# Moving one transpose behind the first chain, swapping two PSUM banks, and unsplitting a layer norm

### What does this kernel compute?

```python
xz = einsum('btd,ed->bte', x, Win)            # 1024 -> 4096
xi, z = split(xz, 2)
lam = exp(-8 * softplus(omega) * sigmoid(xi @ Wl.T + bl))
v   = xi @ Wv.T + bv                          # 2048 x 2048
def step(h, (x_t, v_t, lam_t)):
    Qh = h - 2.0 * v_t * ((v_t . h) / (v_t . v_t))
    return lam_t * Qh + (1.0 - lam_t) * x_t
h  = scan(step, xi[:, 0], ...)
a  = (silu(z) * h) @ Wout.T                   # 2048 -> 1024
y1 = layernorm(x + a)
y2 = layernorm(y1 + quantise(y1) @ (ternary - 1).T + bias)
```

### What does the change do?

Three edits. The transpose of `XG` into bank 5 and its copy to `XGT` stood ahead of `pump(7)`; they now stand after the first `dhg`, just ahead of their one reader. In `chain`, the squarings now write bank 7 and the transposes bank 4, the other way round than before; `gamma_bcast` still uses bank 7, and the matmul that reads `XGT` bank 4. The first layer norm no longer takes its row sum and sum of squares in two halves that are then added; it takes each over all 1024 columns, as the second one did already.

```diff
         drain[7] = t_xg
         drain[4] = t_S
-        t_xgt = r.do("tensor", lambda e: e.transpose(pb[5][:, 0:128], XG[:, :],
-                                                     IDE[:, :]),
-                     waits=(t_xg, t_u0, t_k1), inc="pe")
-        fill[5] = t_xgt
-        t_xgt = r.do("scalar", lambda e: e.activation(
-            XGT[:, :], pb[5][:, 0:128], AF.Copy), waits=(t_xgt,), inc="ac")
-        drain[5] = t_xgt
         drain[6] = t_S1
         pump(7)
...
             t_tp = r.do("tensor", lambda e, i=sbuf_S: e.transpose(
-                pb[7][:, 0:128], i[:, :], IDE[:, :]),
-                waits=(t_Ssrc, drain.get(7)), inc="pe")
+                pb[4][:, 0:128], i[:, :], IDE[:, :]),
+                waits=(t_Ssrc, drain.get(4)), inc="pe")
...
-                t_sq = mm(pb[4][:, 0:128], cs[:, :], pcur[:, :], True, True,
-                          waits=(prev_p, prev_s, drain.get(4)), inc="pe")
+                t_sq = mm(pb[7][:, 0:128], cs[:, :], pcur[:, :], True, True,
+                          waits=(prev_p, prev_s, drain.get(7)), inc="pe")
...
         t_st2, t_g20, t_h0, t_tmp0 = dhg(0, t_gbe0, sti0, t_state)
         t_g2c[0] = t_g20
+        t_xgt = r.do("tensor", lambda e: e.transpose(pb[5][:, 0:128], XG[:, :],
+                                                     IDE[:, :]),
+                     waits=(t_xg, t_u0, t_k1, drain.get(5)), inc="pe")
+        fill[5] = t_xgt
+        t_xgt = r.do("scalar", lambda e: e.activation(
+            XGT[:, :], pb[5][:, 0:128], AF.Copy), waits=(t_xgt,), inc="ac")
+        drain[5] = t_xgt
         t_mvx = mm(pb[4][:, 0:1], XGT[:, :], ub0[:, :], True, True,
                    waits=(t_xgt, t_g0, drain.get(4)), inc="pe")
...
-        def ln(r1s, outs, wv, wa, slot, wv0=None):
+        def ln(r1s, outs, wv, wa, slot):
...
+            t_sm = r.do("vector", lambda e, i=r1s, o=su: e.reduce_sum(o, i, X),
+                        waits=wv, inc="dv")
+            t_sq = r.do("scalar", lambda e, i=r1s, o=outs, q=sq: e.activation(
+                o, i, AF.Square, accum_out=q), waits=wv + wa, inc="ac")
...
-            t_y1[tc] = ln(r1s, y1s, (t_r1h[1],), split_done["stage"], 2 * tc,
-                          wv0=(t_r1h[0],))
+            t_y1[tc] = ln(r1s, y1s, (t_r1,), split_done["stage"], 2 * tc)
```

More of the change, by code:

```diff
@@ L129, in build @@
     RSC = sb("RSC", [128, 1], F32)
-    STT = sb("STT", [128, 28], F32)
+    STT = sb("STT", [128, 20], F32)
     BFN = sb("BFN", [128, D], F32)
@@ L676, in chain @@
             t_tp = r.do("tensor", lambda e, i=sbuf_S: e.transpose(
-                pb[7][:, 0:128], i[:, :], IDE[:, :]),
-                waits=(t_Ssrc, drain.get(7)), inc="pe")
-            fill[7] = t_tp
+                pb[4][:, 0:128], i[:, :], IDE[:, :]),
+                waits=(t_Ssrc, drain.get(4)), inc="pe")
+            fill[4] = t_tp
             t_st_ = r.do("scalar", lambda e: e.activation(
-                STA[:, :], pb[7][:, 0:128], AF.Copy),
+                STA[:, :], pb[4][:, 0:128], AF.Copy),
                 waits=(t_tp,), inc="ac")
-            drain[7] = t_st_
+            drain[4] = t_st_
             cs = STA
@@ L701, in chain @@
                 nxt_s = STB if cs is STA else STA
-                t_sq = mm(pb[4][:, 0:128], cs[:, :], pcur[:, :], True, True,
-                          waits=(prev_p, prev_s, drain.get(4)), inc="pe")
-                fill[4] = t_sq
+                t_sq = mm(pb[7][:, 0:128], cs[:, :], pcur[:, :], True, True,
+                          waits=(prev_p, prev_s, drain.get(7)), inc="pe")
+                fill[7] = t_sq
                 t_ep = r.do("scalar", lambda e, o=nxt_p: e.activation(
-                    o[:, :], pb[4][:, 0:128], AF.Copy),
[L707 to L714, removed]
+                    o[:, :], pb[7][:, 0:128], AF.Copy),
+                    waits=(t_sq,), inc="ac")
+                drain[7] = t_ep
+                t_tp = r.do("tensor", lambda e, i=nxt_p: e.transpose(
+                    pb[4][:, 0:128], i[:, :], IDE[:, :]),
+                    waits=(t_ep, drain.get(4)), inc="pe")
+                fill[4] = t_tp
+                t_es = r.do("scalar", lambda e, o=nxt_s: e.activation(
+                    o[:, :], pb[4][:, 0:128], AF.Copy),
                     waits=(t_tp,), inc="ac")
-                drain[7] = t_es
+                drain[4] = t_es
                 pcur, cs = nxt_p, nxt_s
@@ L912, in build @@
             ksl[2] = ksl[3] = woout[2]
-        def ln(r1s, outs, wv, wa, slot, wv0=None):
[L915 to L940, removed]
+        def ln(r1s, outs, wv, wa, slot):
+            c = slot * 5
+            su, sq, mn, vr, rs_ = (STT[:, c + i:c + i + 1] for i in range(5))
+            t_sm = r.do("vector", lambda e, i=r1s, o=su: e.reduce_sum(o, i, X),
+                        waits=wv, inc="dv")
+            t_sq = r.do("scalar", lambda e, i=r1s, o=outs, q=sq: e.activation(
+                o, i, AF.Square, accum_out=q), waits=wv + wa, inc="ac")
             t_mn = r.do("vector", lambda e, i=su, o=mn: e.tensor_scalar_mul(
@@ L958, in build @@
         t_y1 = [None] * (TT // 128)
-        t_r1h = [None, None]
         txq_l = [None] * (TT // 128)
@@ L978, in build @@
                 drain[bank] = t_r1
-                t_r1h[dg] = t_r1
-            t_y1[tc] = ln(r1s, y1s, (t_r1h[1],), split_done["stage"], 2 * tc,
-                          wv0=(t_r1h[0],))
+            t_y1[tc] = ln(r1s, y1s, (t_r1,), split_done["stage"], 2 * tc)
             scr = XFM[:, xfo + tc * D:xfo + (tc + 1) * D]
```

### What does the profiler show before the change?

One profiled execution on the slowest core, in us unless ns is written; L12 is line 12 of the kernel. 1 busy time (PEld: TensorE's weight loads), 2 busy tenths in 40 slices (PEclk: granted clock), 3 DMA queues, 4 the chain that ended last, 5 costly groups with the idle time before them and its releaser, 6 DMA issues.

```text
span 3999.0 us, 53289 instructions; the slowest of 8 cores (3956.8 to 3999.0 us)
## 1 busy us (share of the span) xinstructions
PE 3262.0 (82%) x20764; PEld 2567.0 (64%) x20764; DVE 1270.5 (32%) x2396; ACT 568.6 (14%) x1486; POOL 220.2 (6%) x164
## 2 busy tenths in 40 slices
PE   4866568657997899888997899888997899789965
PEld 3644457325885488756885588656885588657852
DVE  1023542423243205232333306222333306221553
ACT  0001001002201112112201211102201220111211
POOL 0000000100002000010002000010002000110020
PEclk9977779768998899988998999988998899889968
DMA  4455542234532365234632465234533454245602
GB/s 140 143 174 168 171 137 75 92 105 145 199 119 85 121 203 188 74 121 153 192 115 84 133 206 169 84 126 148 200 106 100 153 184 144 84 137 169 201 22 84
DMA packets 171370, 545.29 MB, mean 136 GB/s; under 512 B 20083, under 2 KB 28660, under 8 KB 167028
## 3 DMA queue, kind: packets, MB, share of 16 engines
q1 hardware_dynamic: 163444, 516.72, 40.0%
q0 software_dynamic: 5376, 16.78, 1.4%
q10 hardware_dynamic: 2304, 8.39, 0.6%
HBM read 491.48 MB, written 50.33 MB: 135 GB/s over the span
## 4 chain that ended last, share of the span: by engine, by line
PE 61%; DMA 18%; DVE 9%; issue 5%; ACT 4%; POOL 1%; SPq 1%; DVEq 0%; ACTq 0%; POOLq 0%
PE pb L152 59%; DMA WIN<-w_in 5%; DMA WOU<-wos 2%; DMA WLV<-w_l 2%; DMA WLV<-w_v 1%; DMA R<-w_v 1%; DVE XFM L765 1%; DMA R<-w_l 1%; SPq L157 1%; DMA WLV<-wls 1%; DMA WLV<-wvs 1%; DMA WIN<-w_ffn 1%; PE pb L709 1%; DMA WOU<-w_out 1%; PE pb L1003 1%
## 5 line engine op out<-in xcount | busy, mean ns | idle before, releaser
L152 PE MATMUL pb<-XI,WLV 128*128 128x256 bf16 x11520 | 1297.4, 276 | 93.3 <-DVE KK L384 36.6
L152 PEld LDWEIGHTS pb<-XI,WLV 128*128 128x128 bf16 x11520 | 1138.2, 99 | 252.3 <-issue 106.3
L152 PE MATMUL pb<-XFM,WIN 128*128 128x256 f32 x4096 | 1016.9, 407 | 124.5 <-DMA WIN<-w_in 68.1
L152 PEld LDWEIGHTS pb<-XFM,WIN 128*128 128x128 f32 x4096 | 825.8, 205 | 288.7 <-issue 162.1
L152 PE MATMUL pb<-WOU,LAM 128*128 128x512 bf16 x1410 | 329.2, 388 | 66.6 <-DVE WOU L864 28.1
L388 DVE TENSOR_TENSOR_SCAN GC<-LAM,ZRO 128x256 f32<-128x256 f32 x128 | 88.6, 692 | 761.7 <-ACT LAM L365 748.9
L152 PEld LDWEIGHTS pb<-WOU,LAM 128*128 128x128 bf16 x1410 | 136.0, 99 | 250.5 <-issue 104.8
L260 DVE TENSOR_TENSOR XI<-pb,XI 128x256 bf16<-128x256 f32 x128 | 53.6, 423 | 503.6 <-ACT XI L257 503.6
L757 POOL TENSOR_TENSOR KK<-VB,GB 128x512 f32<-128x512 f32 x16 | 44.5, 2780 | 2668.6 <-ACT GB L733 2668.6
L152 PE MATMUL pb<-XI,Y 128*128 128x256 bf16 x768 | 118.4, 330 | 80.2 <-DVE Y L309 40.5
L975 DVE TENSOR_TENSOR R<-pb,XTM 128x512 f32<-128x512 f32 x32 | 22.1, 689 | 446.8 <-PE pb L152 443.3
(11 more groups left out here) (175 smaller groups left out, 2191.0 us busy)
## 6 DMA issues: line engine op xcount, KB each, us to landing
WIN<-w_in SPq DMA_DIRECT2D x256, 512.0 KB, 3.6
WLV<-wls SPq DMA_DIRECT2D x224, 512.0 KB, 4.9
WLV<-wvs SPq DMA_DIRECT2D x224, 512.0 KB, 4.8
WOU<-wos SPq DMA_DIRECT2D x224, 256.0 KB, 3.2
XFM<-x_fm POOLq DMA_DIRECT2D x64, 128.0 KB, 7.9
XTM<-x_tm POOLq DMA_DIRECT2D x16, 512.0 KB, 5.1
WLV<-w_l SPq DMA_DIRECT2D x8, 1024.0 KB, 7.4
wls<-WLV SPq DMA_DIRECT2D x16, 512.0 KB, 4.6
```

The lines of the kernel that those rows point to most:

```text
L152: return e.matmul(o, l, rr, start=st, stop=sp)
```

### How fast was the old version?

| what | value |
|---|---|
| timed runs | 4019.04 and 4384.73 us, median 4201.89 us |
| the profiled execution's own time | 4000.79 us |
| its span (slowest core, core 0) | 3999.0 us |
| spans of the 8 cores | 3956.8 to 3999.0 us |
| mean granted TensorE clock, core 0 | 0.902 |
| TensorE busy | 3262.0 us, 82% |
| VectorE busy | 1270.5 us, 32% |
| ScalarE busy | 568.6 us, 14% |
| share of the ending chain: TensorE, DMA, VectorE | 61%, 18%, 9% |

### What was predicted before the run?

The prediction took TensorE to bound the kernel where the change acts. Its terms, -38 - 13 - 1 + 12 - 8 = -48 us on about 4005, gave a forecast of 3957 us, with a range of 3925 to 4005.

### Faster or slower?

Run time went down by 1.2%.

The changed kernel took 3945.53 us (median of 11 runs; the kernel before took 3998.65 us, median of 10 runs beside it). In some executions of either kernel the cores of a die ran at a lower granted clock and took longer, so the ratio is taken without these: it is 0.9881, with a 95% interval of 0.9845 to 0.9918, or 48 us less (33 to 62). The profiled execution has a span of 3934.1 us on its slowest core, core 4.

The account below looks back on a forecast made before the run.

Parts of the forecast that it names:

- 38 of idle time: Behind the Gram stage: TensorE's stop before the XG transpose disappears in seven tiles, 7 x 5.45 = 38 us less.
- 13 of clock: First stage 1 matmuls behind the stop: the clock need not fall, 1.9 us a tile, 13 us less in all.
- 1 in the last tile: Last tile, which has no groups to pump: a gain of about 1 us.
- The rival that the prediction named: Earlier groups only wait for weights or banks; 51 us don't come, 12 us stay: 4015 us; no chance of its own.
- What was given back between the chains: Between the two chains, on the path to the second states: 1.5 x 8 = 12 us more.
- one round through bank 5: Between the two chains: the round now stands on the path to the second states, 0.80 + 0.28 us more a tile.
- up to 0.5 us of waiting for bank 4: Second chain's first transpose: waits until bank 4 is read, at most half a round, 0.5 us more a tile.
- The layer norm: Unsplit norm: one 1.22 us reduction for two of 0.68, two additions dropped; 0.5 us for each of 16 rows, 8 us less.
- the main term: Behind the Gram stage, transpose no longer ahead of the seven groups: 38 us idle, 13 clock, 1 last tile less.

### Why was the prediction right?

**The main cause.** The kernel went from 3998.65 to 3945.53 us because a transpose no longer stood ahead of seven independent groups of matmuls in TensorE's queue. It needed an input that VectorE and ScalarE finished some 5.5 us after the Gram stage, and everything behind it waited too. With the transpose moved alone, the stretch from the Gram stage to the end of the first chain fell from 541.1 to 486.6 us over 8 tiles; with the whole change it is 486.1, and with the change in place and only that wait put back it is 538.8. The prediction had 52 us for it: 38 of idle time, 13 of clock and 1 in the last tile. It was 55.0.

**The idle time.** The prediction took 5.45 us in each of seven tiles, 38 us, from the idle time in front of the transpose. In the changed kernel the transpose waits for nothing (0.2 us of idle time where there were 43.6), and the groups run at once, with no idle time behind the Gram stage in tile 3. Filling the stop showed that 55.0 - 13.2 = 42 us don't come from the clock; the 4 us over the 38 are the transpose's own 0.45 us a tile, which also left that stretch, and the 0.7 us of the last tile. There the prediction had 1 us for the move; the move alone gave 0.2 us (25.4 to 25.2), and the other 0.5 comes with the swapped banks (24.7; the unsplit layer norm alone gave none). With bank 7 for the first transpose of the chain, that transpose must wait until XG has been copied out of bank 7; with bank 4 it began 1.7 us after the Gram stage in place of 5.3. In the other seven tiles the groups cover that wait.

The rival that the prediction named, groups that wait for their weights in place of the transpose, did not come about: those waits are three of 0.4 us in tile 3. Its time of 4015 us doesn't follow from the prediction's own terms either, which give 4005 - 1 + 12 - 8 = 4008.

**The clock.** The prediction took 1.9 us a tile, 13 us, because the granted clock fell to 0.71 behind the stop, which is a mix of TensorE's two levels, 1.2 and 2.4 GHz. With 12 useless matmuls put into the stop of the kernel before, the clock stayed at 1.00 and the stretch from the Gram stage to the end of the first chain shrank by 13.2 us though the transpose ran no earlier. Between the Gram stage and the first chain the mean granted clock of the seven tiles was 0.90 before, and 1.00 both with these matmuls and in the changed kernel; in the first chain itself it was 1.00 in all three. So the stop cost 7.8 us a tile and not only the 5.45 us of idle time: 1.9 us more by the clock and 0.45 us for the transpose itself. The Trainium skill says on the page "TensorE: Matmul & The Clock Gate", in "What's actually happening", that the throttled clock is the default and that activity releases it. By that rule the filler should keep the clock up, and the trace agrees: 1.00 with it, 0.71 without.

**What was given back between the chains: near in the sum, short of a term.** The prediction had 12 us for it, one round through bank 5 (1.08 us) and up to 0.5 us of waiting for bank 4, in 8 tiles. Measured between the two copies of GB: 13.9 us. Only 8.7 of them lie where the prediction put all 12, between the first copy of GB and the second chain's first matmul: 10.6 us over 8 tiles before, 17.4 with the move alone, 19.4 with the whole change. So the round cost 0.84 us a tile and not 1.08; its transpose runs while GB is still being copied. The swapped banks cost 0.25 us: they make the second chain's first transpose write bank 4, which the matmul on XGT has just filled, and it waits 0.50 us until ScalarE has read it; but the matmul behind it also needs what ScalarE makes of that reading, and would have waited for most of that time anyway.

The other 5 us appeared inside the second chain, for which the prediction had nothing. In the seven tiles with groups TensorE's idle time there is the same in both kernels (51.8 us), while its busy time went from 123.6 to 128.8 us and the mean granted clock from 0.736 to 0.719 (medians of the cores). In the last tile, where no groups stand in between, the chain takes 19.0 us in both. With the move alone some 2 of the 5 us appear; what is left for the swapped banks is within the spread of the cores. Why the clock is lower there was not tried, nor were the banks swapped alone.

**The layer norm: right in the sum, wrong in its step.** The prediction had 0.5 us for each of 16 rows of tokens, since one reduction of 1.22 us replaces two of 0.68 and two additions go. With the unsplit norm alone, the first 128 tokens of a tile gained 1.1 us over 8 tiles (0.14 each) and the second 9.0 (1.1 each). In the first, the durations mislead: the two halves overlapped each other and the addition before them, so that from the start of that addition the sums took 1.88 us, and the single reduction, which starts once the addition is done, ends after 2.01. Only the small additions were saved, less that. The wait of 0.30 us that the prediction read in tile 3 was not typical either: six of the eight tiles had none before and gained 0.05 us each, tiles 0 and 3 gained some 0.4. In the second, what counts is the order of VectorE's queue, as the timeline of tile 3 in the kernel before shows:

```profile
2268.43 0.63 ACT L935 ACTIVATE Y<-R 128x512 f32<-128x512 f32 x1
...
2269.26 0.16 DVE L939 TENSOR_TENSOR STT<-STT 128x1 f32<-128x1 f32 x1 [2.80 <-ACT Y L935]
2269.37 0.15 DVE L941 TENSOR_SCALAR STT<-STT 128x1 f32<-128x1 f32 x1
...
2269.63 0.16 DVE L943 TENSOR_TENSOR STT<-STT 128x1 f32<-128x1 f32 x1
2269.90 0.16 DVE L945 SCALAR_TENSOR_TENSOR STT<-STT 128x1 f32<-128x1 f32 x1
...
2270.40 1.28 ACT L950 ACT_TABLE_LOAD   x1 [1.24 <-DVE STT L948]
```

and in the kernel after:

```profile
2227.10 0.15 DVE L921 TENSOR_SCALAR STT<-STT 128x1 f32<-128x1 f32 x1
2227.71 0.16 DVE L923 TENSOR_TENSOR STT<-STT 128x1 f32<-128x1 f32 x1 [0.46 <-DVE STT L921]
2228.36 1.05 ACT L919 ACTIVATE Y<-R 128x1024 f32<-128x1024 f32 x1
...
2229.61 0.16 DVE L925 SCALAR_TENSOR_TENSOR STT<-STT 128x1 f32<-128x1 f32 x1 [1.74 <-ACT Y L919]
...
2230.11 1.28 ACT L930 ACT_TABLE_LOAD   x1 [0.61 <-DVE STT L928]
```

Before, in the second 128 tokens, the addition of the two half sums of squares (line 939) waited for ScalarE, and the mean and its square (941, 943), which needed nothing from ScalarE, waited behind it: 1.14 us from there to the load of the root's table. After, they are done by then (lines 921 and 923), and it is 0.50 us from line 925 to that load. ScalarE, which comes late to these squares because it copies transposes first, also has one pass that ends, its sum read, 1.14 us after it began (2228.36 to 2229.50) in place of two that took 1.53 us (2267.63 to 2269.16). It is the same fault as the main one, on another engine: a step that waits, in front of steps that needn't.

**The sum.** Predicted -48 us; the timed ratio gives -48 (-33 to -62), the four stretches -51. The mechanism of the main term was right, and it carries the result. That the rest came so close is partly luck: the main term was 3 us short, the layer norm's 2 short though its gain came from another place, and the cost between the chains 2 short, as the difference of two misses, 3 us too much for the two steps that it named and nothing for the 5 us in the second chain.

### What carries over to other kernels?

Engines run their queues in order, so look at the instruction that is first to wait behind a stage and ask which of those behind it need its input; put independent matmuls ahead of it. Price a stop of TensorE by its idle time plus what the matmuls behind it lose to the clock (here 5.45 us of idle time and 1.9 us of clock a tile). And put the late instruction where its input is ready but no chain runs yet: right behind the seven groups it took out the same stop (487.2 us from the Gram stage to the end of the first chain, over 8 tiles, against 541.1) without the 14 us that its place between the chains and what came with it cost.

### What did the runs show of the hardware?

- A granted clock of 0.71 behind a stop of 5.8 us came back to 1.00 when the stop was filled with matmuls whose result nobody reads; 24 more records a tile cost nothing and saved 1.9 us.
- An f32 matmul of 256 columns leaves two records and takes about 0.44 us at full clock (24 in 10.53 us). A count of records is twice the count of calls.
- Two VectorE reductions of 512 columns, 0.68 us each, start 0.59 us apart, and the first starts before an addition whose result it doesn't need has ended (2252.06, where the addition runs from 2251.45 to 2252.14); a reduction that needs the addition's result starts only after it (2213.25 behind 2212.46 + 0.69).
- At full clock the seven groups take 26.3 us in tile 3, 3.7 us each, of which three waits for weights are 1.3 us; behind the stop, with the clock at 0.71 for the first 9.6 us, they took 29.2.
